# Scores and row maxima in four column strips of 32, the product with the values in two halves, and TensorE's pass loop written out

## The chip, the cores and the metric

The kernel runs on one core of a Trainium2 chip. The metric is the time of the whole program on the device in microseconds (us), the median of three runs: 4316.43 us (4314.46 to 4317.36). The engines are TensorE (PE in the rows; its weight loads are PEld), VectorE (DVE), ScalarE (ACT), GpSimd (POOL), and SyncE (SP), which issues the DMAs. In this program PE's input is in SBUF, the on-chip memory, and its output goes to PSUM, which has 8 banks of 128 partitions by 512 float32.

## The reference, cut to what matters

The layer works on x of 4 x 2048 tokens by 256. It is a feed-forward half step, an attention with 16 heads of 16, and a second half step. Only the attention is touched by the change:

```python
q = _apply_rope(q, cos, sin)
k = _apply_rope(k, cos, sin)
scores = jnp.einsum('bhqd,bhkd->bhqk', q, k) * scale
attn = jax.nn.softmax(scores, axis=-1)
ctx = jnp.einsum('bhqk,bhkd->bhqd', attn, v)
```

Batch and heads make 64 (batch, head) pairs with 2048 queries and 2048 keys each.

## The kernel before, in words

There are three phases: `project_phase` (first half step, projections, rope; tiles `a_`), `attention_phase` (tiles `b_`), `output_phase` (output projection, second half step; tiles `c_`). The change is inside the attention's PE program.

The attention runs as 64 passes. A pass m is four heads (`QUAD`) and 512 queries; four passes make a group, which has its own stacks of q and k. The softmax needs the row maxima ahead of the exponentials, so pass m+1's maxima (and the first 27 of pass m+2) are computed while pass m does its exponentials. PE therefore interleaves three kinds of work:

- a *unit* (line 993): queries as weights, 96 rows by 128 columns of bf16, against 512 keys, into one of three PSUM banks (`bank_of`, `NM = 3`). DVE reduces each bank to 128 maxima (line 1124) and frees it. There are 64 units in a pass, and before a unit PE waits until the unit three before it has been reduced.
- *scores* (line 1049): a block of 128 keys as weights, 99 rows by 128 columns of bf16, against 512 queries, into one of four banks. ACT turns two banks at once into exponentials `probs` (line 1097).
- *values* (line 1010, `add_values`): for four heads, 128 keys by 32 columns of float32 as weights (V with a column of ones) against 512 exponentials, each head into its own 32 partitions of one bank `acc`. Each of the four is recorded as two matmuls of PE, since the operands are float32.

A pass has 16 key blocks. Here a *key block* means one turn of the loop `for kb in range(KB)` in `step`: two scores, a unit, two scores, a unit, the values of the block before, two units. That order is written by hand; nothing else schedules PE. Once a pass, between two units, PE also turns a small tile of shifts (`turn`, line 1001, a 128 x 128 transpose), DVE copies it out (line 1113), and SP writes it in 12 small DMAs as extra rows of the q stack (line 924); the next pass's first scores wait for those rows (`rows_s`). The shifts come from one more DVE reduction a pass (line 1127) and five small POOL operations.

PE's passes 2 to 61 are one hardware loop of 30 turns with two passes in its body (`pe.Fori`); passes 0, 1, 62 and 63 are written out. In the loop the addresses and the values waited for come from registers, which costs PE's sequencer instructions of its own (`pe.snap`, `bass.ds` with a register). DVE and ACT have loops of the same form and SP one over groups; those stay.

Of the kernel before, what the change touches and what calls it, by code (L numbers as in the profile page):

```python
# [12 lines left out]
P = 128  # L13
BATCH, SEQ, D = 4, 2048, 256
# [7 lines left out]
CH = 512  # L22
# [3 lines left out]
QUAD = 4  # L26
GROUPS = BATCH * HEADS // QUAD
QC = SEQ // CH
KB = SEQ // P
VW = 32  # L30
# [4 lines left out]
SR = HD * len(Q_PART)  # L35
# [6 lines left out]
def wait(eng, sem, value):  # L42

    if not (isinstance(value, int) and value <= 0):
        eng.wait_ge(sem, value)
# [771 lines left out]
def attention_phase(nc, phase, w, qk_dram, v_dram, ctx_dram):  # L817
    def sb(name, shape, dt=F32):
        return phase.enter_context(nc.sbuf_tensor("b_" + name, shape, dt))

    def sem(name):
        return phase.enter_context(nc.semaphore("b_" + name))
# [35 lines left out]
    pv_s = sem("pv_done")  # L858
    user_s = sem("max_bank_ready")
# [10 lines left out]
    def bank_of(place):  # L870
        return banks[:, QUAD + 1 + place % NM, :]

    def done(n, place):

        if isinstance(n, int) and n == 0:
            return place + 1 if place < TURN else place
        if isinstance(n, int) and n == PASSES:
            return n * NU
        return n * NU + place

    def bank_free(n, place):
# [12 lines left out]

    with nc.Block() as block:
# [88 lines left out]
        @block.tensor  # L984
        def _(pe):
            pe.wait_ge(ident_s, 2)

            def unit(n, place, slot, at):

                pair, piece = divmod(place - (place > TURN), KP)  # L990
                j, tile = divmod(pair, TT)
                wait(pe, freed_s, bank_free(n, place))
                pe.matmul(bank_of(place), q_stack[0:SR, bass.ds(at + (j * SEQ + tile * P), P)],  # L993
                          k_stack[0:SR, bass.ds(slot + (j * SEQ + piece * CH), CH)],
                          start=True, stop=True).then_inc(user_s, 1)

            def turn(n):

                pe.wait_ge(parts_s, n)
                pe.wait_ge(freed_s, bank_free(n, TURN))  # L1000
                pe.transpose(bank_of(TURN)[:, 0:P // 2].bitcast(BF16), shift_parts[:, :], ident_b[:, :]).then_inc(user_s, 1)

            def add_values(m, kb):

                if kb == 0:
                    wait(pe, ctx_s, m)
                if kb % 4 == 0:
                    pe.wait_ge(v_s[kb // 4], (m // QC + 1) * 16)
                for j in range(QUAD):
                    last = pe.matmul(acc[VW * j:VW * (j + 1), :], v_sb[:, kb, j, :], probs[:, kb % 2, j, :],  # L1010
                                     start=(kb == 0), stop=(kb == KB - 1))
                last.then_inc(pv_s, 1)

            def places(n, first, end):

                if isinstance(n, int) and n == PASSES:
                    return [(n, TURN, None, None)] if first <= TURN < end else []
                slot, at = slot_of(n), slot_of(n) + (n % QC) * CH
                if not isinstance(n, int):
                    slot, at = pe.snap(slot), pe.snap(at)  # L1020
                return [(n, place, slot, at) for place in range(first, end) if place != TURN or not (isinstance(n, int) and n == 0)]

            def users(todo, count):

                while count and todo:
                    n, place, slot, at = todo.pop(0)
                    if place == TURN:
                        turn(n)
                    else:
                        count -= 1  # L1030
                        if place == 0:
                            pe.wait_ge(stack_s, (n // QC + 1) * LOADS)
                        unit(n, place, slot, at)

            def step(m):

                todo = []
                if not (isinstance(m, int) and m + 1 >= PASSES):
                    todo = places(m + 1, AHEAD, NU) + places(m + 2, 0, AHEAD)
                if isinstance(m, int) and m == 0:  # L1040
                    pe.wait_ge(ones_s, 1)
                pe.wait_ge(rows_s, (m + 1) * ROWS)
                kslot = pe.snap(slot_of(m)) if not isinstance(m, int) else slot_of(m)
                qat = pe.snap(kslot + (m % QC) * CH) if not isinstance(m, int) else kslot + (m % QC) * CH

                def scores(kb, half):

                    for j in (2 * half, 2 * half + 1):
                        last = pe.matmul(banks[:, j, :], k_stack[:, bass.ds(kslot + (j * SEQ + kb * P), P)],  # L1049
                                         q_stack[:, bass.ds(qat + j * SEQ, CH)], start=True, stop=True)  # L1050
                    last.then_inc(score_s, 1)

                for kb in range(KB):
                    s = m * KB + kb
                    wait(pe, exp_s, 2 * s - 1)
                    scores(kb, 0)
# [21 lines left out]
            add_values(PASSES - 1, KB - 1)  # L1078

        @block.scalar  # L1080
        def _(act):
# [311 lines left out]
```

## Time and profile before

| what | value |
|---|---|
| median of three runs | 4316.43 us |
| span of the profiled execution | 4315.3 us |
| PE matmul busy | 4105.1 us (95%) |
| PE weight loads busy | 1868.9 us (43%) |
| DVE busy | 3511.1 us (81%) |
| ACT busy | 2585.6 us (60%) |
| POOL busy | 567.8 us (13%) |

The profile gives no time for the profiled execution other than its span; it lies 1.1 us below the median of the runs. Busy times are unions: two matmuls that overlap count once. A matmul's row has its whole duration, from its start to its modelled end, so the next one may start long before it ends; what counts for throughput is the distance from start to start. The attention takes the stretch from about 750 to 3765 us, and PE's clock was granted in full in the passes between. "[0.84 <-DVE ...]" at the end of a row is idle time of that engine ahead of the row, and what released it.

### The profile page before, as it was taken

The numbers are of one execution on the slowest core, as the hardware profiler recorded it, in microseconds if no ns is written. First come the engines' busy times: TensorE is split into PE (matmuls) and PEld (weight loads), VectorE is DVE, ScalarE is ACT, GpSimd is POOL, SyncE is SP. The second block draws the span as 40 slices with busy tenths as digits, with TensorE's granted clock in tenths as the row PEclk, the third lists the DMA queues.
The fourth block names the chain that finished last, engine by engine and source line by source line (L and its number), as shares of the span: only waits on it lengthen the run. The fifth ranks groups of instructions, "written<-read, shape, count | busy, mean of one in ns | idle before, by whom it ended". The sixth has DMA issues, their size and how long they took to land. (4 is left out here: it accounts for less than half of the span.)

```text
span 4315.3 us, 82614 instructions
## 1 busy us (share of the span) xinstructions
PE 4105.1 (95%) x23552; PEld 1868.9 (43%) x23552; DVE 3511.1 (81%) x6453; ACT 2585.6 (60%) x3018; POOL 567.8 (13%) x971
## 2 busy tenths in 40 slices
PE   7999994999999999999999999999999999889999
PEld 6778773222222222222222222222222222278888
DVE  6888884988888888888888888888888888367676
ACT  4444441366666666666666666666666666644454
POOL 3666665000000000000000000000000000011111
PEclk9999996799999999999999999999999999999999
DMA  3232325133023030321303023030311000011111
GB/s 100 93 111 97 105 95 108 18 47 44 23 29 44 8 44 5 46 33 16 46 5 44 15 37 44 8 44 5 47 27 22 17 5 15 25 64 63 63 68 40
DMA packets 159829, 190.98 MB, mean 44 GB/s; under 512 B 22305, under 2 KB 122273, under 8 KB 159777
## 3 DMA queue, kind: packets, MB, share of 16 engines
q1 hardware_dynamic: 159776, 190.31, 20.3%
q8 instruction: 30, 0.49, 0.0%
q14 instruction: 23, 0.18, 0.0%
HBM read 113.98 MB, written 75.50 MB: 44 GB/s over the span
## 5 line engine op out<-in xcount | busy, mean ns | idle before, releaser
L1124 DVE TENSOR_REDUCE b_maxes<-b_banks 128x1 f32<-128x512 f32 x4096 | 2557.0, 684 | 424.3 <-PE b_banks L993 409.8
L1097 ACT ACTIVATE b_probs<-b_banks 128x1024 f32<-128x1024 f32 x2048 | 1984.9, 1021 | 1014.9 <-PE b_banks L1049 1014.6
L993 PE MATMUL b_banks<-b_k_stack,b_q_stack 96*128 (+1 forms) x4096 | 1424.5, 387 | 72.9 <-DMA b_k_stack<-qk_dram 40.0
L1049 PE MATMUL b_banks<-b_q_stack,b_k_stack 99*128 (+1 forms) x4096 | 1222.1, 379 | 0.8 <-ACT b_probs L1097 0.2
L1010 PE MATMUL b_banks<-b_probs,b_v 128*32 128x512 f32 x8192 | 1091.7, 605 | 0.6 <-ACT b_probs L1097 0.6
L993 PEld LDWEIGHTS b_banks<-b_k_stack,b_q_stack 96*128 (+1 forms) x4096 | 319.8, 97 | 1258.5 <-DVE b_maxes L1124 690.7
L1049 PEld LDWEIGHTS b_banks<-b_q_stack,b_k_stack 99*128 (+1 forms) x4096 | 398.5, 98 | 491.2 <-ACT b_probs L1097 25.8
L974 POOL TENSOR_TENSOR b_shift_parts<-b_shift,b_one 128x16 bf16<-128x16 f32 x64 | 14.2, 221 | 2881.8 <-DVE b_shift L1127 2881.8
L1010 PEld LDWEIGHTS b_banks<-b_probs,b_v 128*32 128x32 f32 x8192 | 161.2, 108 | 420.2 <-issue 418.2
L192 PE MATMUL a_banks<-w_w_hi,a_hT_hi 128*128 128x256 f32 x512 | 148.0, 289 | 4.4 <-DVE a_hT_lo L320 4.1
L192 PE MATMUL c_banks<-w_w_hi,c_hT_hi 128*128 128x256 f32 x512 | 145.6, 284 | 2.1 <-issue 2.1
L192 PE MATMUL a_banks<-w_w_hi,a_hT_lo 128*128 128x256 f32 x512 | 145.1, 283 | 0.0
L192 PE MATMUL a_banks<-w_w_lo,a_hT_hi 128*128 128x256 f32 x512 | 144.8, 283 | 0.0
L192 PE MATMUL c_banks<-w_w_lo,c_hT_hi 128*128 128x256 f32 x512 | 144.4, 282 | 0.0
L192 PE MATMUL c_banks<-w_w_hi,c_hT_lo 128*128 128x256 f32 x512 | 144.3, 282 | 0.0
L320 DVE TENSOR_TENSOR c_hT_lo<-c_hidden,c_hT_hi 128x512 fp32r<-128x512 f32 x128 | 88.4, 690 | 62.2 <-ACT c_hidden L313 62.2
L256 ACT ACTIVATE c_xnT_hi<-c_banks 128x512 fp32r<-128x512 f32 x32 | 17.4, 595 | 179.2 <-PE c_banks L250 179.2
L311 ACT ACTIVATE a_hT_hi<-a_banks,w_b 128x512 fp32r<-128x512 f32 x128 | 88.1, 688 | 57.4 <-PE a_banks L192 51.9
L192 PE MATMUL a_banks<-a_xnT_hi,w_w_hi 128*128 128x512 f32 x256 | 110.0, 430 | 1.9 <-DVE a_top L341 1.4
L311 ACT ACTIVATE c_hT_hi<-c_banks,w_b 128x512 fp32r<-128x512 f32 x128 | 87.9, 687 | 38.8 <-PE c_banks L192 34.1
L320 DVE TENSOR_TENSOR a_hT_lo<-a_hidden,a_hT_hi 128x512 fp32r<-128x512 f32 x128 | 87.1, 682 | 26.5 <-ACT a_hidden L313 25.4
L192 PE MATMUL c_banks<-c_xnT_hi,w_w_hi 128*128 128x512 f32 x256 | 108.3, 423 | 0.2 <-ACT c_hidden L313 0.2
(171 smaller groups left out, 4181.6 us busy)
## 6 DMA issues: line engine op xcount, KB each, us to landing
qk_dram<-a_parts SPq DMA_DIRECT2D x16, 1536.0 KB, 5.9
b_q_stack<-qk_dram SPq DMA_DIRECT2D x96, 256.0 KB, 13.3
b_k_stack<-qk_dram SPq DMA_DIRECT2D x96, 256.0 KB, 15.0
v_dram<-a_v_sb SPq DMA_DIRECT2D x16, 1024.0 KB, 4.3
b_v<-v_dram SPq DMA_DIRECT2D x64, 256.0 KB, 3.2
ctx_dram<-b_ctx_sb SPq DMA_DIRECT2D x64, 256.0 KB, 2.4
c_raw<-ctx_dram SPq DMA_DIRECT2D x16, 1024.0 KB, 5.0
b_q_stack<-b_shift_t SPq DMA_DIRECT2D x768, 1.0 KB
```

The lines of the kernel that those rows point to most:

```text
L192: last = pe.matmul(out, left(a, k), right(b, k), start=(n == 0), stop=(n == 3 * blocks - 1))
L256: act.activation(dst[0][:, k, :], f.tr[k], ACT.Copy).then_inc(sem, 1)
L311: act.activation(f.hT[0][:, b, :], f.up[b % 2], ACT.Gelu_apprx_tanh, bias=f.b1[:, b:b + 1]).then_inc(f.h_hi_s, 1)
L320: dve.tensor_tensor(f.hT[1][:, b, :], f.hidden[:, b % 2, :], f.hT[0][:, b, :].bitcast(F32), ALU.subtract).then_inc(f.h_lo_s, 1)
L974: pool.tensor_tensor(shift_parts[:, 0 * PAIRS:1 * PAIRS], shift[:, :], one[:, :], ALU.mult).then_inc(split_s, 1)
L993: pe.matmul(bank_of(place), q_stack[0:SR, bass.ds(at + (j * SEQ + tile * P), P)], k_stack[0:SR, bass.ds(slot + (j * SEQ + piece * CH), CH) ...
L1010: last = pe.matmul(acc[VW * j:VW * (j + 1), :], v_sb[:, kb, j, :], probs[:, kb % 2, j, :], start=(kb == 0), stop=(kb == KB - 1))
L1049: last = pe.matmul(banks[:, j, :], k_stack[:, bass.ds(kslot + (j * SEQ + kb * P), P)], q_stack[:, bass.ds(qat + j * SEQ, CH)], start=True, ...
L1097: act.activation(probs[:, kb % 2, 2 * half:2 * half + 2, :], banks[:, 2 * half:2 * half + 2, :], ACT.Exp, scale=SCORE_SCALE).then_inc(exp_ ...
L1124: dve.reduce_max(maxes[:, pair, piece:piece + 1], bank_of(place), axis=X).then_inc(freed_s, 1)
```

## The change

A unit and a score of 128 weight columns become four matmuls of 32 weight columns each, strip c writing partitions 32c to 32c+31 of the same bank from the same moving operand. The values of a key block are done for queries 0 to 255 and then for 256 to 511, and one of the two units that followed them now stands between the halves. PE's loop over passes is gone: the Python loop writes out all 64, so registers are not used for addresses in the PE program.

```diff
-                pe.matmul(bank_of(place), q_stack[0:SR, bass.ds(at + (j * SEQ + tile * P), P)],
-                          k_stack[0:SR, bass.ds(slot + (j * SEQ + piece * CH), CH)],
-                          start=True, stop=True).then_inc(user_s, 1)
+                for c in range(QUAD):
+                    last = pe.matmul(bank_of(place)[VW * c:VW * (c + 1), :], q_stack[0:SR, qat + VW * c:qat + VW * (c + 1)],
+                                     k_stack[0:SR, kat:kat + CH], start=True, stop=True)
+                last.then_inc(user_s, 1)
...
+                cols = slice(part * CH // 2, (part + 1) * CH // 2)
                 for j in range(QUAD):
-                    last = pe.matmul(acc[VW * j:VW * (j + 1), :], v_sb[:, kb, j, :], probs[:, kb % 2, j, :],
-                                     start=(kb == 0), stop=(kb == KB - 1))
-                last.then_inc(pv_s, 1)
+                    last = pe.matmul(acc[VW * j:VW * (j + 1), cols], v_sb[:, kb, j, :], probs[:, kb % 2, j, cols],
+                                     start=(kb == 0 and part == 0), stop=(kb == KB - 1 and part == 1))
+                if part == 1:
+                    last.then_inc(pv_s, 1)
...
-                        last = pe.matmul(banks[:, j, :], k_stack[:, bass.ds(kslot + (j * SEQ + kb * P), P)],
-                                         q_stack[:, bass.ds(qat + j * SEQ, CH)], start=True, stop=True)
+                        for c in range(QUAD):
+                            last = pe.matmul(banks[VW * c:VW * (c + 1), j, :], k_stack[:, kat + VW * c:kat + VW * (c + 1)],
+                                             q_stack[:, qat:qat + CH], start=True, stop=True)
...
-                    if kb:
-                        add_values(m, kb - 1)
-                    elif not (isinstance(m, int) and m == 0):
-                        add_values(m - 1, KB - 1)
-                    users(todo, 2)
+                    for part in range(2):
+                        if kb:
+                            add_values(m, kb - 1, part)
+                        elif not (isinstance(m, int) and m == 0):
+                            add_values(m - 1, KB - 1, part)
+                        users(todo, 1)
...
-            step(0)
-            step(1)
-            with pe.Fori(1, (PASSES - 2) // 2) as half:
-                for part in range(2):
-                    step(2 * half + part)
-            step(PASSES - 2)
-            step(PASSES - 1)
+            for m in range(PASSES):
+                step(m)
```

On PE, the second half of a key block in the loop's body before (L1049 scores, L993 unit, L1010 values; ISA and REGISTER_ALU are the sequencer's register work, `b_max_bank_freed` is the semaphore of DVE's reductions):

```order
L1049 ISA [waits b_exped]
L1049 MATMUL b_banks<-b_q_stack,b_k_stack 128x512
L1049 ISA
L1049 MATMUL b_banks<-b_q_stack,b_k_stack 128x512
L45 REGISTER_ALU
L993 ISA [waits b_max_bank_freed]
L993 MATMUL b_banks<-b_k_stack,b_q_stack 128x512
L1010 MATMUL b_banks<-b_probs,b_v 32x512 x4
L45 REGISTER_ALU
L993 MATMUL b_banks<-b_k_stack,b_q_stack 128x512 [waits b_max_bank_freed]
L45 REGISTER_ALU
L993 MATMUL b_banks<-b_k_stack,b_q_stack 128x512 [waits b_max_bank_freed]
```

The same place of a key block after (L1055 scores, L996 unit, L1014 values), followed by the turn of the shifts (L1004), as it stands once a pass:

```order
L1055 MATMUL b_banks<-b_q_stack,b_k_stack 32x512 [waits b_exped]
L1055 MATMUL b_banks<-b_q_stack,b_k_stack 32x512 x7
L996 MATMUL b_banks<-b_k_stack,b_q_stack 32x512 [waits b_max_bank_freed]
L996 MATMUL b_banks<-b_k_stack,b_q_stack 32x512 x3
L1014 MATMUL b_banks<-b_probs,b_v 32x256 x4
L996 MATMUL b_banks<-b_k_stack,b_q_stack 32x512 [waits b_max_bank_freed]
L996 MATMUL b_banks<-b_k_stack,b_q_stack 32x512 x3
L1014 MATMUL b_banks<-b_probs,b_v 32x256 x4
L1004 MATMUL b_banks<-b_ident_b,b_shift_parts 128x128 [waits b_max_bank_freed,b_shift_parts]
L996 MATMUL b_banks<-b_k_stack,b_q_stack 32x512 [waits b_max_bank_freed]
L996 MATMUL b_banks<-b_k_stack,b_q_stack 32x512 x3
```

Every matmul outside the turn now has 32 weight columns, a unit stands between the halves of the values, the semaphore waits are on the first strip of a unit or of a pair of scores, and the register rows are gone. The DVE, ACT, POOL and SP programs keep their order.

On PE, the end of the loop's body before (the last values and units of a pass, then the branch), and the first scores of the pass that is written out behind it:

```order
L1010 MATMUL b_banks<-b_probs,b_v 32x512 x4
L45 REGISTER_ALU
L993 MATMUL b_banks<-b_k_stack,b_q_stack 128x512 [waits b_max_bank_freed]
L45 REGISTER_ALU
L993 MATMUL b_banks<-b_k_stack,b_q_stack 128x512 [waits b_max_bank_freed]
L1072 REGISTER_ALU
L1072 COMPARE_AND_BRANCH
L1049 MATMUL b_banks<-b_q_stack,b_k_stack 128x512 [waits b_exped,b_shift_rows]
```

After the change no branch stands between two passes of the attention on PE.

## Rows read from the trace of the kernel before

**Rows 1.** One key block, PE by timeline: start us, us, line, tile, count

```profile
2005.51 0.38 PE L993 MATMUL b_banks<-b_k_stack,b_q_stack 96*128 x1
2005.82 1.07 PE L1010 MATMUL b_banks<-b_probs,b_v 128*32 128x512 f32 x8
2006.82 0.60 PE L993 MATMUL b_banks<-b_k_stack,b_q_stack 96*128 x2
2007.26 0.60 PE L1049 MATMUL b_banks<-b_q_stack,b_k_stack 99*128 x2
2007.70 0.38 PE L993 MATMUL b_banks<-b_k_stack,b_q_stack 96*128 x1
2007.92 0.59 PE L1049 MATMUL b_banks<-b_q_stack,b_k_stack 99*128 x2
2008.35 0.38 PE L993 MATMUL b_banks<-b_k_stack,b_q_stack 96*128 x1
2008.66 0.64 PE L1010 MATMUL b_banks<-b_probs,b_v 128*32 128x512 f32 x4
```

**Rows 2.** Busy us (x instructions) by engine, PEclk, DMA share, GB/s

```profile
857.00:903.00 46.00, 45.72 (x261) 13.56 (x257) 39.97 (x67) 31.39 (x33) 1.10 (x5) 1.00 0.62 73
1880.00:2066.00 186.00, 183.93 (x1031) 55.11 (x1030) 161.24 (x266) 126.34 (x133) 4.39 (x20) 1.00 0.19 28
```

**Rows 3.** The page's groups (section 5), DVE's reductions of the units

```profile
L1124 DVE TENSOR_REDUCE b_maxes<-b_banks 128x1 f32<-128x512 f32 x4096 | 2557.0, 684 | 424.3 <-PE b_banks L993 409.8
```

**Rows 4.** That block's values, by tile: durations min/median/max ns, first, last start

```profile
L1010 PEld LDWEIGHTS b_banks<-b_probs,b_v x8: 106/108/109, 2005.8 to 2005.9; 128*32 128x32 f32 x8
L1010 PE MATMUL b_banks<-b_probs,b_v x8: 592/604/617, 2005.8 to 2006.3; 128*32 128x512 f32 x8
```

**Rows 5.** The same key block's value weights, PEld by timeline

```profile
2005.82 0.16 PEld L1010 LDWEIGHTS b_banks<-b_probs,b_v 128*32 128x32 f32 x8 [0.42 <-issue]
```

**Rows 6.** PE by timeline where the pass's last maximum and the turn stand

```profile
1900.96 0.39 PE L993 MATMUL b_banks<-b_k_stack,b_q_stack 96*128 x1 [0.38 <-DVE b_maxes L1124]
1901.27 1.06 PE L1010 MATMUL b_banks<-b_probs,b_v 128*32 128x512 f32 x8
...
1904.11 1.06 PE L1010 MATMUL b_banks<-b_probs,b_v 128*32 128x512 f32 x8
...
1907.26 0.64 PE L1010 MATMUL b_banks<-b_probs,b_v 128*32 128x512 f32 x4
```

**Rows 7.** DVE by timeline there: the shift reduction

```profile
1901.24 0.22 DVE L1127 TENSOR_REDUCE b_shift<-b_maxes 128x16 f32<-128x64 f32 x1
```

**Rows 8.** PE by timeline over a turn of the loop (branch behind 1919.60)

```profile
1918.60 1.06 PE L1010 MATMUL b_banks<-b_probs,b_v 128*32 128x512 f32 x8
...
1920.15 0.60 PE L1049 MATMUL b_banks<-b_q_stack,b_k_stack 99*128 x2
...
1921.84 1.07 PE L1010 MATMUL b_banks<-b_probs,b_v 128*32 128x512 f32 x8
```

**Rows 9.** All turns of the shifts, by line: durations ns, first and last start

```profile
L1001 PE MATMUL b_banks<-b_ident_b,b_shift_parts x64: 221/221/266, 792.7 to 3714.2; 128*128 128x128 bf16 x64
```

**Rows 10.** DVE by timeline in the first pass's maxima, nothing else running

```profile
779.48 10.25 DVE L1124 TENSOR_REDUCE b_maxes<-b_banks 128x1 f32<-128x512 f32 x17
```

**Rows 11.** SP by timeline: the shift rows' DMAs

```profile
1906.59 8.70 SPq L924 DMA_DIRECT2D b_q_stack<-b_shift_t  x12
```

**Rows 12.** Instruction DMAs in the written-out passes 0 and 1 (811 to 903 us)

```profile
q8 instruction: 4, 0.07, 0.3%
```

**Rows 13.** The page's DMA issues (section 6), the shortest landing

```profile
ctx_dram<-b_ctx_sb SPq DMA_DIRECT2D x64, 256.0 KB, 2.4
```

**Rows 14.** PE's last transposes before the attention, by line 606

```profile
L606 PE MATMUL a_banks<-w_ident,a_qk_rot x12: 272/273/445, 704.4 to 710.2; 128*128 128x128 f32 x12
```

**Rows 15.** PE's sequencer just ahead of them, by line 604

```profile
L604 PEldq EVENT_SEMAPHORE  x2: 51/51/51, 705.1 to 709.4; - x2
```

**Rows 16.** PE's sequencer just behind them, by line 474

```profile
L474 PEldq DRAIN  x1: 1115/1115/1115, 709.5 to 709.5; - x1
```

More of the change, by code:

```diff
@@ L991, in unit @@
                 j, tile = divmod(pair, TT)
+                qat = at + j * SEQ + tile * P
+                kat = slot + j * SEQ + piece * CH
                 wait(pe, freed_s, bank_free(n, place))
-                pe.matmul(bank_of(place), q_stack[0:SR, bass.ds(at + (j * SEQ + tile * P), P)],
-                          k_stack[0:SR, bass.ds(slot + (j * SEQ + piece * CH), CH)],
-                          start=True, stop=True).then_inc(user_s, 1)
+                for c in range(QUAD):
+                    last = pe.matmul(bank_of(place)[VW * c:VW * (c + 1), :], q_stack[0:SR, qat + VW * c:qat + VW * (c + 1)],
+                                     k_stack[0:SR, kat:kat + CH], start=True, stop=True)
+                last.then_inc(user_s, 1)
             def turn(n):
@@ L1001, in turn, with add_values @@
                 pe.transpose(bank_of(TURN)[:, 0:P // 2].bitcast(BF16), shift_parts[:, :], ident_b[:, :]).then_inc(user_s, 1)
-            def add_values(m, kb):
-                if kb == 0:
+            def add_values(m, kb, part):
+                if kb == 0 and part == 0:
                     wait(pe, ctx_s, m)
-                if kb % 4 == 0:
+                if kb % 4 == 0 and part == 0:
                     pe.wait_ge(v_s[kb // 4], (m // QC + 1) * 16)
+                cols = slice(part * CH // 2, (part + 1) * CH // 2)
                 for j in range(QUAD):
-                    last = pe.matmul(acc[VW * j:VW * (j + 1), :], v_sb[:, kb, j, :], probs[:, kb % 2, j, :],
-                                     start=(kb == 0), stop=(kb == KB - 1))
-                last.then_inc(pv_s, 1)
+                    last = pe.matmul(acc[VW * j:VW * (j + 1), cols], v_sb[:, kb, j, :], probs[:, kb % 2, j, cols],
+                                     start=(kb == 0 and part == 0), stop=(kb == KB - 1 and part == 1))
+                if part == 1:
+                    last.then_inc(pv_s, 1)
             def places(n, first, end):
@@ L1018, in places @@
                 slot, at = slot_of(n), slot_of(n) + (n % QC) * CH
-                if not isinstance(n, int):
-                    slot, at = pe.snap(slot), pe.snap(at)
                 return [(n, place, slot, at) for place in range(first, end) if place != TURN or not (isinstance(n, int) and n == 0)]
@@ L1042, in step @@
                 pe.wait_ge(rows_s, (m + 1) * ROWS)
-                kslot = pe.snap(slot_of(m)) if not isinstance(m, int) else slot_of(m)
-                qat = pe.snap(kslot + (m % QC) * CH) if not isinstance(m, int) else kslot + (m % QC) * CH
+                kslot = slot_of(m)
+                qslot = kslot + (m % QC) * CH
                 def scores(kb, half):
                     for j in (2 * half, 2 * half + 1):
-                        last = pe.matmul(banks[:, j, :], k_stack[:, bass.ds(kslot + (j * SEQ + kb * P), P)],
-                                         q_stack[:, bass.ds(qat + j * SEQ, CH)], start=True, stop=True)
+                        kat = kslot + j * SEQ + kb * P
+                        qat = qslot + j * SEQ
+                        for c in range(QUAD):
+                            last = pe.matmul(banks[VW * c:VW * (c + 1), j, :], k_stack[:, kat + VW * c:kat + VW * (c + 1)],
+                                             q_stack[:, qat:qat + CH], start=True, stop=True)
                     last.then_inc(score_s, 1)
@@ L1069, in _ @@
             users(places(1, 0, AHEAD), NU)
-            step(0)
-            step(1)
-            with pe.Fori(1, (PASSES - 2) // 2) as half:
-                for part in range(2):
-                    step(2 * half + part)
-            step(PASSES - 2)
-            step(PASSES - 1)
+            for m in range(PASSES):
+                step(m)
             pe.wait_ge(exp_s, 2 * PASSES * KB)
-            add_values(PASSES - 1, KB - 1)
+            for part in range(2):
+                add_values(PASSES - 1, KB - 1, part)
         @block.scalar
```

## The prediction

> **What bounds the kernel now.** I read the page's groups first, then the busy times of a stretch of the attention, then PE's timeline in it, one key block at a time. Over four passes PE is busy 183.9 of 186 us, DVE 161.2, ACT 126.3, at a granted clock of 1.00, which is 2.4 GHz [rows 2]. DVE loses nearly all of its idle time ahead of the reductions to waits on PE's units [rows 3]. So PE's order sets the pace, and the question is what PE does with a key block.
>
> A key block is 2.84 us, from one start of the values to the next (2005.82 to 2008.66) [rows 1]. In it the reader sees two speeds. From 2007.26 to 2008.35 five matmuls of 512 columns go by in 1.09 us, 0.217 us each; their weights are loaded under the matmul ahead. Eight such (four units, four scores) are 1.74 us. Around the values it is slower. The unit at 2005.51 has the values behind it only 0.31 us later, 0.09 more than its turn; and from 2005.82 to the next unit at 2006.82 are 1.00 us, where float32 values of 512 columns, four heads side by side and two matmuls each, should take four turns of 0.217, 0.87. So 2.84 = 12 turns of 0.217 (2.61) and 0.23 at the two borders between 128-column and 32-column matmuls. "Four heads side by side" is itself read there: eight matmuls of about 0.6 us are done in 1.07 us [rows 1, 4].
>
> Passes: the 64 turns of the shifts, one a pass, lie (3714.2 − 792.7)/63 = 46.4 us apart [rows 9]. 16 key blocks of 2.84 are 45.4. The other 1.0 is three things: the block with the turn takes 3.15 (1904.11 to 1907.26), +0.31; the loop's branch makes one of 3.24 (1918.60 to 1921.84), +0.40 every second pass [rows 6, 8]; and what is left, about 0.5, I give to the block with the pass's last maximum, where PE idles 0.38 on DVE ahead of the unit at 1900.96 [rows 6].
>
> **The change part by part.**
>
> *Strips.* Units and scores go from 8 matmuls to 32 in a key block, the values from 8 to 16 of half the length. In groups of four strips these are 4 + 4 + 4 = 12 groups, each streaming as long as one turn of 512 columns. If strips of a group run side by side as the four heads do, and the next group's weights are loaded under the group ahead, a key block is 12 × 0.217 = 2.61 us, and both borders are gone: −0.23 us. The values show the second condition too: the eight weight loads of the two matmuls per head are over within 0.16 us of the values' start [rows 5], long before the second four matmuls start at 2006.3, and the eight last 592 to 617 ns with a median of 604, so four are of each kind [rows 4]. I read the longer as the first four, behind the switch, and the 25 ns as what a load costs that nothing hides.
>
> Bounds on a group. Below: 512 columns at 2.4 GHz are 0.2133 us, a key block 2.56. Above: 25 ns exposed in every group, 0.242 us, a key block 2.90. I take 0.217, since the second matmul of the values is the nearest row and shows no exposed load; both ends go into the range.
>
> *A rule against this.* Rows 4 has 106 to 109 ns for a load of 32 columns in float32. The Trainium skill (TensorEngine Tiling (Array Packing), Restrictions and Gotchas) says that column tiling excludes the fast weight load, so each strip's load would be slow where the 128-column one was fast. By that rule alone the sum keeps the 25 ns in each group, which is the upper bound above; by rows 4 and 5 it is hidden, since a load of a tenth of a microsecond lies under a stream of 0.2. The exposed load is the first rival.
>
> *The halves and the unit between them.* Cost nothing in PE's turns: two halves of 256 columns stream as long as one of 512. What they buy is even spacing: a unit every 3 groups, 0.65 us. DVE alone needs (10.25 − 0.68)/16 = 0.598 us for a unit [rows 10], 0.68 being about its mean duration [rows 3], so DVE needs 2.39 us a key block and does not become the bound. ACT's 126.3 us over four passes are 1.97 a key block, the copies of the context among them [rows 2]. With three banks a unit's bank is wanted again 1.95 us after it starts, and is reduced by about 0.4 (a matmul's own duration) + 0.68 = 1.1; so 0.85 us of slack cover the shift reduction (0.22 us, about 0.4 with what is around it, from 1901.24) [rows 7]. I let the 0.5 go. If that cover is thinner, 0.2 to 0.5 us a pass come back, 12 to 31 us in all.
>
> *The turn* stays 128 columns wide in the midst of strips, so it alone pays both borders: 0.23 plus its own 0.05, say 0.30 a pass, as now.
>
> *The loop written out.* Removes the branch, 0.20 a pass on average. The register work costs little now: pass 1, which is written out, has 261 matmuls in 46 us, and the loop 1031 in 186 [rows 2], 5.67 and 5.54 a us, so without registers and branch PE is at most 2% quicker. I take nothing beyond the branch. What it adds is instructions: 48 matmuls and 48 loads a key block instead of 16 and 16.
>
> *What is released next.* The shift rows are the tightest wait behind the turn. Turn to next pass is now 14.8 us (the turn stands one unit behind the values of 1904.11, at about 1905.3, the next scores at 1920.15) [rows 6, 8]. DVE's copy, then SP's issues from 1906.59 for 8.70 us [rows 11], then a landing of some 2.4 us, the shortest the page shows [rows 13], end 12.4 us behind the turn. With key blocks of 2.61 the five and a bit that follow the turn are 13.3 us. It stays hidden with about 0.9 to spare, and would decide only below 2.4 us a key block.
>
> **The sum.** A pass is 16 × 2.61 + 0.30 = 42.06 instead of 46.4, −4.34. Pass 63 has no units, pass 62 only 37 of them, so 62.5 passes count: −271 us. From the profiled span of 4315.3 that leaves 4044; the median of the runs lies 1.1 above its span: **4045 us**. The first and third phases do not change, nor do the first pass's 64 units, which DVE sets at 0.598 us each [rows 10].
>
> **The rivals.**
>
> *Loads are not hidden in strips.* A group costs up to 0.242, a key block 2.90, a pass 46.4 + 0.3: 4315 + 62.5 × 0.3 = 4334 with all 25 ns, and no change (4316) with 23. For: only the switch into 32 columns is seen in the trace, never a steady run of strips. Against: the second four matmuls [rows 4, 5]. Half of this rival is partial exposure, between 4130 and 4300.
>
> *The instructions do not arrive (slower).* Written out, the attention is 64 × 16 × 96 = 98,304 loads and matmuls. In passes 0 and 1, 32 key blocks of 32, 1024 instructions, came with 4 instruction packets in 0.07 MB [rows 12], so 256 a packet of about 16 KB, and the change needs 384 packets, one every 2.61 × 256/96 = 7.0 us. A whole DMA lands in 2.4 us [rows 13]; if PE asks for a packet only when the last is used up, each costs that: 384 × 2.4 = 922 us, 4967. If it asks ahead, nothing, until a landing passes 7.0 us, which the stack loads could bring about in a part of each group. Against: in passes 0 and 1 packets came too, and I see no gap of that size there. At half of the price it would be 4500.
>
> *The sequencer is too slow (slower).* 96 instructions in 2.61 us are 27 ns each. Register instructions take it some 50 ns, like the semaphore wait of 51 [rows 15]; at 50 ns a key block would be 4.8 us, and the kernel 4315 + 62.5 × (77.1 − 46.4) = 6230. Against: behind the wait at 709.4 (done after 51 ns) stand four loads and four matmuls, and the sequencer had passed all eight when its drain began at 709.5, though the last matmul started at 710.2 [rows 14 to 16]: at most 0.15 us for eight, 19 ns each. The Trainium skill (TensorE: Matmul & The Clock Gate, Part 2) gives about 62 ns per matmul where the sequencer's microcode decodes; by its figure 48 matmuls are an estimated 2.98 us a key block and the kernel near 4410. The trace speaks against that mode.
>
> **How the numbers follow.** The forecast (12 hidden turns, 3985 to 4130: from 2.56 and half of the turn's cost, to 2.69) gets 0.74; loads exposed 0.11, of it 0.06 between 4130 and 4300 and 0.05 at no change or just above; instructions late 0.10; sequencer 0.03; anything else slower 0.02. A change of 0.2%, 8.6 us, is about what a measurement here can tell from none. Faster: 0.74 + 0.06 = 0.80. Within 0.2%: 0.05. Slower: 0.15. The range reaches from 3985 to 4325, so that the cases of late or slow instructions are left out.
>
> **What would show it.** Right: PE's timeline with starts of four strips a few ns apart and groups 0.213 to 0.22 us apart, no gap of 0.09 at the values, a key block of 2.59 to 2.65, turns of the shifts 42 us apart, DVE's idle time under 0.25 us a key block. Wrong by loads: groups 0.24 apart and a key block near 2.85. Wrong by supply: the instruction queue with hundreds of packets and PE idle by "issue" about every 7 us. Wrong by DVE: units that wait for reductions at 0.6 us while PE idles, which would put the key block at 2.4 to 2.6 and make the forecast too high or show the bound I cost at nothing.

## The result, and the profile after

The changed kernel takes 4212.9 us (median of four runs, 4206.2 to 4224.67) against 4316.77 for the kernel before on the same chip, a ratio of 0.9761 with a 95% interval of 0.9742 to 0.9779. That is 104 us faster, where 271 were forecast: the time lies 168 us above the forecast. Nearly all of the forecast is in the trace, and what is missing is one term that it set to nothing, TensorE's supply of instructions.

First the profile page of the changed kernel: the instruction queue, one group of DVE's and one of PE's.

```profile
q8 instruction: 402, 6.59, 0.7%
...
L1127 DVE TENSOR_REDUCE b_maxes<-b_banks 128x1 f32<-128x512 f32 x4096 | 2659.4, 690 | 214.8 <-PE b_banks L996 209.5
...
L1055 PE MATMUL b_banks<-b_q_stack,b_k_stack 99*32 99x512 bf16 x16384 | 1317.4, 384 | 52.9 <-issue 50.3
```

The reductions' idle time is half of what [rows 3] had. New is the idle time of PE "by issue": the engine waited for nothing that the profile shows.

One key block of a pass without a stall, PE by timeline, answers to [rows 1] (start, us, line, tile, count); below it the weights of its values, PEld by timeline, which answer to [rows 5].

```profile
2002.02 0.39 PE L996 MATMUL b_banks<-b_k_stack,b_q_stack 96*32 96x512 bf16 x4
2002.24 0.61 PE L1055 MATMUL b_banks<-b_q_stack,b_k_stack 99*32 99x512 bf16 x8
2002.67 0.39 PE L996 MATMUL b_banks<-b_k_stack,b_q_stack 96*32 96x512 bf16 x4
2002.89 0.61 PE L1014 MATMUL b_banks<-b_probs,b_v 128*32 128x256 f32 x8
2003.33 0.39 PE L996 MATMUL b_banks<-b_k_stack,b_q_stack 96*32 96x512 bf16 x4
2003.54 0.61 PE L1014 MATMUL b_banks<-b_probs,b_v 128*32 128x256 f32 x8
2003.98 0.39 PE L996 MATMUL b_banks<-b_k_stack,b_q_stack 96*32 96x512 bf16 x4
2004.20 0.61 PE L1055 MATMUL b_banks<-b_q_stack,b_k_stack 99*32 99x512 bf16 x8
2004.63 0.39 PE L996 MATMUL b_banks<-b_k_stack,b_q_stack 96*32 96x512 bf16 x4
```

```profile
2002.68 0.34 PEld L1014 LDWEIGHTS b_banks<-b_probs,b_v 128*32 128x32 f32 x8
```

From the unit at 2002.02 to the same unit of the next key block at 2004.63 are 2.61 us, 12 groups of 0.217; a unit of four strips is seen to take 0.22 (2002.02 to 2002.24, 2002.67 to 2002.89), the eight matmuls of scores 0.43 and those of values 0.44, with no jump at their borders. That is the forecast's key block.

Now a pass with a stall: PE by timeline, and below it the busy times of three stretches around it (us, then busy us and instructions of PE, PEld, DVE, ACT and POOL, PEclk, DMA share, GB/s).

```profile
856.14 0.42 PE L996 MATMUL b_banks<-b_k_stack,b_q_stack 96*32 96x512 bf16 x4
856.36 0.64 PE L1014 MATMUL b_banks<-b_probs,b_v 128*32 128x256 f32 x7
863.62 0.58 PE L1014 MATMUL b_banks<-b_probs,b_v 128*32 128x256 f32 x1 [6.62 <-issue]
863.62 1.01 PE L996 MATMUL b_banks<-b_k_stack,b_q_stack 96*32 96x512 bf16 x4
864.02 1.46 PE L1055 MATMUL b_banks<-b_q_stack,b_k_stack 99*32 99x512 bf16 x8
864.87 1.04 PE L996 MATMUL b_banks<-b_k_stack,b_q_stack 96*32 96x512 bf16 x4
```

```profile
842.00:850.00 8.00, 8.00 (x152) 4.46 (x148) 8.00 (x13) 6.54 (x8) 0.00 (x0) 1.00 1.02 125
862.50:868.50 6.00, 4.88 (x48) 2.22 (x51) 2.08 (x3) 2.05 (x2) 0.00 (x0) 0.50 1.05 114
868.70:874.70 6.00, 6.00 (x112) 3.38 (x108) 5.66 (x9) 3.88 (x4) 0.00 (x0) 0.97 0.07 11
```

The stall stands between the seventh and the eighth of eight matmuls of the values. No semaphore is waited for between them, and their operands have long been there: the eighth instruction itself was missing. What ran at that time was the load of a group's stacks, 12 DMAs of 256 KB that SP issued one behind the other from 841.46; the transfer engines were full (DMA share 1.02 to 1.05) until about 868, and idle behind that (0.07). And behind the 6.62 us without work the granted clock is 0.50, the 1.2 GHz level: from 864.02 to 864.87 the eight matmuls of the scores take 0.85 us, where 0.43 is the rule. From about 869 it is granted in full again (0.97 over the stretch from 868.70).

The instruction DMAs (queue 8) show the same: first 842 to 864 us, then 2000 to 2022, without a load.

```profile
q8 instruction: 2, 0.03, 1.1%
...
q8 instruction: 3, 0.05, 0.9%
```

At one packet every 7.0 us (256 instructions, 96 of them in 2.61 us) 22 us need three. In the first stretch the two started at 844.9 and 859.6, 14.7 us apart. Moving a packet took no longer than 2.0 us anywhere in this trace; it is its start that was late. The other stalls go the same way. Between 820 and 3400 us two packets start 11.6 to 17.4 us apart 23 times, and 23 times TensorE stands still for 1.0 to 7.7 us; each of these stalls ends 2.8 to 4.0 us after the late packet has started. Six spacings of 9.2 to 10.3 us go without a stall.

What this adds up to, PE's waits from 820 to 3400 us (us in all, times, longest; of the 24 one is under 0.2 us) and the turns of the shifts, which answer to [rows 9]:

```profile
PE b_banks L1014 <- issue: 51.5, 10, 6.9
PE b_banks L1055 <- issue: 50.3, 9, 7.7
PE b_banks L996 <- issue: 9.5, 5, 3.1
...
L1004 PE MATMUL b_banks<-b_ident_b,b_shift_parts x64: 229/229/262, 790.7 to 3607.1; 128*128 128x128 bf16 x64
```

The turns lie (3607.1 − 790.7)/63 = 44.70 us apart, but no pass has that length: 15 take from 49.5 to 56.5 us, one for each of the 15 groups that is loaded while passes run, and the others 42.0 to 42.4, but for the last, 40.2, in which units are missing.

### The profile page after: what moved, and what is told of

It is laid out like the page before. It is cut to its first block and busy times, and to the rows that moved or that the text cites. A ratio compares the mean times of both kernels' runs of the same rounds, so it can differ in the third digit from the quotient of the medians.

```text
span 4204.4 us, 137559 instructions
## 1 busy us (share of the span) xinstructions
PE 3911.8 (93%) x56320; PEld 2551.3 (61%) x56320; DVE 3615.9 (86%) x6453; ACT 2587.4 (62%) x3018; POOL 567.1 (13%) x971
## 5 line engine op out<-in xcount | busy, mean ns | idle before, releaser
L1127 DVE TENSOR_REDUCE b_maxes<-b_banks 128x1 f32<-128x512 f32 x4096 | 2659.4, 690 | 214.8 <-PE b_banks L996 209.5
L996 PE MATMUL b_banks<-b_k_stack,b_q_stack 96*32 96x512 bf16 x16384 | 1760.8, 390 | 51.3 <-DMA b_k_stack<-qk_dram 40.3
L1055 PE MATMUL b_banks<-b_q_stack,b_k_stack 99*32 99x512 bf16 x16384 | 1317.4, 384 | 52.9 <-issue 50.3
L1014 PE MATMUL b_banks<-b_probs,b_v 128*32 128x256 f32 x16384 | 1316.1, 383 | 52.1 <-issue 51.5
L1014 PEld LDWEIGHTS b_banks<-b_probs,b_v 128*32 128x32 f32 x16384 | 582.5, 112 | 409.4 <-issue 65.1
L996 PEld LDWEIGHTS b_banks<-b_k_stack,b_q_stack 96*32 96x32 bf16 x16384 | 519.3, 96 | 491.2 <-issue 91.1
L1055 PEld LDWEIGHTS b_banks<-b_q_stack,b_k_stack 99*32 99x32 bf16 x16384 | 520.6, 98 | 451.1 <-issue 72.0
L256 ACT ACTIVATE c_xnT_hi<-c_banks 128x512 fp32r<-128x512 f32 x32 | 17.4, 596 | 179.0 <-PE c_banks L250 179.0
```

The lines of the kernel that those rows point to most:

```text
L256: act.activation(dst[0][:, k, :], f.tr[k], ACT.Copy).then_inc(sem, 1)
L996: last = pe.matmul(bank_of(place)[VW * c:VW * (c + 1), :], q_stack[0:SR, qat + VW * c:qat + VW * (c + 1)], k_stack[0:SR, kat:kat + CH], st ...
L1014: last = pe.matmul(acc[VW * j:VW * (j + 1), cols], v_sb[:, kb, j, :], probs[:, kb % 2, j, cols], start=(kb == 0 and part == 0), stop=(kb = ...
L1055: last = pe.matmul(banks[VW * c:VW * (c + 1), j, :], k_stack[:, kat + VW * c:kat + VW * (c + 1)], q_stack[:, qat:qat + CH], start=True, st ...
L1127: dve.reduce_max(maxes[:, pair, piece:piece + 1], bank_of(place), axis=X).then_inc(freed_s, 1)
```

## The experiments

The theory (A): the burst of 12 loads keeps instruction packets from TensorE for longer than the 7.0 us that one lasts, and each stall is followed by some microseconds at half clock; without it the forecast holds. The rivals: (A') the loss goes by the bytes loaded or by the number of bursts, not by how long a burst lasts; (B) PE waits there for data or a semaphore, not for instructions; (C) written-out code starves PE by itself, whatever the data traffic. Apart from these the forecast's other terms could be wrong as well, and hide behind the stalls. The first two runs took the burst away in different ways, a later one the strips.

Each ratio below is to the kernel before, measured on the same chip, with its 95% interval.

### Small loads

```diff
+                        if not isinstance(g, int):
+                            src, dst = src[0:1], dst[0:1]
                         sp.dma_start(dst, src).then_inc(stack_s, 16)
```

> The changed kernel, but from the fourth group on each stack load copies only the first of its 16 rows of a head, 16 KB instead of 256 KB; the count of DMAs and all waits stay, and the later groups' scores are computed from what the stacks held before. Theory A (a packet of PE's instructions lands late when the 3 MB of a stack load are queued on the same DMA engines): with the loads of 13 of 15 groups gone, PE's gaps of 6 to 8 us by 'issue' stay only at the two full loads in passes 0 and 1; 4213 falls to about 4065 us (4045 and two stalls of 10). Theory B (PE waits for data or a semaphore there, not for instructions): the waits keep their order, a stall stays in each group, 4150 us or more. Theory C (written-out code starves PE whatever the data traffic): gaps stay, 4213.

This kernel leaves out 15 of 16 rows of each later load, so those groups' scores are computed from what the stacks held before; only its time is of use.

Measured: 4063.83 us (4061.55 to 4064.5), ratio 0.9414 [0.9398, 0.9430]. PE's waits by issue, 820 to 3400 us:

```profile
PE b_banks L1016 <- issue: 12.4, 2, 6.5
```

Two stalls are left, in the two passes that still load whole stacks (groups 1 and 2). TensorE has as many instructions as in the changed kernel, and as many DMAs run; what is gone is the burst's data. B, which expected 4150 or more, and C, which expected 4213, fall.

### Paced loads

The same 12 loads with all their data, three a pass: one behind the first scores of key block 0, of 3 and of 6. (Six a pass in the first group's passes, in which two groups are loaded.) SP's loop over groups is written out for it.

```diff
...
+                        if not first <= 2 * r + which < first + count:
+                            continue
+                        if m is not None:
+                            kb = (2 * r + which - first) * 9 // count
+                            sp.wait_ge(score_s, m * KB * 2 + 2 * kb + 1)
...
+                elif g < GROUPS - 2:
+                    load_stacks(g + 2, 3 * qc, 3, m)
```

> The changed kernel with the 12 DMAs of a stack load spread over the passes of a group: three a pass, each behind a wait for the scores of key block 0, 3 or 6 of that pass (six a pass in passes 0 to 3). SP's loop over groups is written out for it. Same bytes, same computation. Theory A: one DMA of 256 KB delays an instruction packet by some 3 us, under the 7.0 us that a packet of 256 instructions lasts, so no gap is left: 4045 to 4065 us, the key blocks all at 2.61. Theory A' (it is the bytes, not the burst: each byte of load costs PE its share): the loss is the same in total, 4190 to 4215. Theory B: 4213.

Measured: 4045.8 us (4043.99 to 4052.91), ratio 0.9376 [0.9360, 0.9391]: the forecast's time to a microsecond. Busy times from 820 to 3400 us, of the changed kernel and of this one; and this one's turns:

```profile
820.00:3400.00 2580.00, 2468.66 (x44106) 1411.21 (x44102) 2404.81 (x3787) 1811.99 (x1893) 63.70 (x290) 0.98 0.21 32
```

```profile
820.00:3400.00 2580.00, 2580.00 (x47145) 1558.86 (x47141) 2563.71 (x4046) 1935.38 (x2023) 67.50 (x305) 1.00 0.14 33
...
L1011 PE MATMUL b_banks<-b_ident_b,b_shift_parts x64: 229/229/265, 795.2 to 3445.3; 128*128 128x128 bf16 x64
```

No idle time at all, a clock of 1.00. (3445.3 − 795.2)/63 is 42.07; without the last pass, which is shorter (40.4), the passes lie between 42.0 and 42.4 and at 42.09 on average, where 42.06 was forecast. The two rows also split what the burst costs. In the same 2580 us the changed kernel does 3039 matmuls fewer, which at this kernel's rate is 3039/47145 × 2580 = 166 us. Of them 2580 − 2468.66 = 111 are idle; the other 55 are work that took longer. Most of that is the half clock behind the stalls: by the trace's clock records PE was busy for 94 us of this stretch at a granted clock of 0.50, which costs half of them, 47. Where the other 8 went isn't shown.

### A control: SP's loop written out, the burst kept

```diff
...
-            with sp.Fori(1, GROUPS - 2) as g:
+            for g in range(1, GROUPS - 2):
                 load_stacks(g + 2)
```

> Control for the paced kernel: the changed kernel with SP's loop over groups written out, and the 12 DMAs of a stack load still issued in one burst. Theory A (the burst starves PE's instruction packets): as the changed kernel, 4195 to 4230 us, with a pass of some 50 to 56 us in each group. Rival (the paced kernel gained from SP's written-out program, not from the pacing): 4046 us.

Measured: 4227.7 us (two runs, 4226.0 to 4229.4), ratio 0.9795 [0.9775, 0.9814]. It stands still by issue 25 times and 122 us between 820 and 3400, the changed kernel 24 times and 111, and it is no faster. So it was the pacing that brought the 167 us, not SP's program.

### How long may a burst be?

Two bursts of six loads a group, and four bursts of three, both from the paced kernel by the key block that a load waits for:

```diff
-                            kb = (2 * r + which - first) * 9 // count
+                            kb = 0
...
-                elif g < GROUPS - 2:
-                    load_stacks(g + 2, 3 * qc, 3, m)
+                elif g < GROUPS - 2 and qc % 2 == 0:
+                    load_stacks(g + 2, 3 * qc, 6, m)
```

The second hunk is in the kernel with two bursts alone.

> The paced kernel with a stack load in two bursts of six DMAs (1.5 MB each), behind the first scores of the first and the third pass of a group. If what counts is whether a packet of instructions lands within the 7.0 us that the one before lasts (theory A), half a burst gives a delay of about half of the 10 us or more that the full one shows: at or under 7, so at most a short stall of 1 to 2 us twice a group, 4046 to 4100 us. If the loss goes with the bytes or with the number of bursts (A'), it is as large as with one burst or larger: 4190 to 4350.

> As the paced kernel (4045.8 us), but the three stack loads of a pass go out together, behind the first scores of the pass: four bursts of 0.79 MB a group, where the kernel with two bursts of 1.57 MB a group measured 4190.8 us. There a burst moved about 115 GB/s, all 16 transfer engines nine tenths busy, for some 13 us (six landings, 9.0 to 10.8 us median), and TensorE stood still 1.3 to 6.4 us behind every one of them; a single load landed in 4.1 us. Theory A (TensorE has some 7 us of instructions ahead, and stands still for what a burst lasts beyond that): three loads are at the transfers 0.79 MB / 115 GB/s = 6.8 us, so no stall or one of under 0.5 us: 4046 to 4075 us. Theory A' (what is lost goes by the bytes loaded in any burst, whatever its length; the two kernels with bursts lost about 125 and 112 us of gaps between them): 56 bursts of some 1.8 us and as much of half clock behind them, 4150 to 4200 us.

Measured: two bursts 4190.84 us (two runs, 4189.64 to 4192.04), ratio 0.9709 [0.9690, 0.9729]; four bursts 4052.17 us (4050.16 to 4057.75), ratio 0.9389 [0.9373, 0.9405]. The first missed what I had expected under A: halving the burst gave back 22 of the 167 us, as the rival A' had it. I had set the border too high. The second then told the two apart: with the same bytes in bursts of half that length the loss is gone, which A' did not have. The rows are DMA issues from 900 to 3400 us (KB each, median us from issue to landing) and PE's waits by issue from 820 to 3400: of the changed kernel (its waits stand above), of two bursts, of four, and the loads of the paced kernel, which has no waits.

```profile
b_k_stack<-qk_dram SPq DMA_DIRECT2D x80, 256.0 KB, 15.8
b_q_stack<-qk_dram SPq DMA_DIRECT2D x79, 256.0 KB, 13.8
```

```profile
b_q_stack<-qk_dram SPq DMA_DIRECT2D x81, 256.0 KB, 9.0
b_k_stack<-qk_dram SPq DMA_DIRECT2D x81, 256.0 KB, 10.8
...
PE b_banks L1062 <- issue: 51.1, 14, 5.9
PE b_banks L1021 <- issue: 40.1, 12, 6.0
PE b_banks L1003 <- issue: 4.6, 3, 2.2
```

```profile
b_q_stack<-qk_dram SPq DMA_DIRECT2D x81, 256.0 KB, 6.6
b_k_stack<-qk_dram SPq DMA_DIRECT2D x81, 256.0 KB, 7.0
...
PE b_banks L1021 <- issue: 2.4, 3, 0.9
PE b_banks L1062 <- issue: 0.4, 1, 0.4
```

```profile
b_q_stack<-qk_dram SPq DMA_DIRECT2D x83, 256.0 KB, 4.1
b_k_stack<-qk_dram SPq DMA_DIRECT2D x83, 256.0 KB, 4.1
```

Read downwards: loads that land in 14 to 16 us go with 111 us of stalls, in 9 to 11 with 96, in 6.6 to 7.0 with 3, in 4.1 with none. The break lies between 7.0 and 9.0, and the border that the prediction had written down, a landing of 7.0 us, stands at its lower edge. That is partly luck: the prediction meant the landing of an instruction packet, and these are landings of loads. Nearer to the cause is the spacing of the instruction packets: at most 8.8 us from start to start in the paced kernel, 11.4 with four bursts, up to 17.6 with two. Over the border two short bursts are nearly as dear as one long: more stalls (29 waits against 24), each shorter. It is not sharp: in the first group's passes the kernels with two and with four bursts load six at once, and lose 1.4 us or less to each.

### Units back to 128 columns

The paced kernel, with one matmul for a unit again, so that units and their neighbours change widths eight times a key block.

```diff
-                for c in range(QUAD):
-                    last = pe.matmul(bank_of(place)[VW * c:VW * (c + 1), :], q_stack[0:SR, qat + VW * c:qat + VW * (c + 1)],
-                                     k_stack[0:SR, kat:kat + CH], start=True, stop=True)
-                last.then_inc(user_s, 1)
+                pe.matmul(bank_of(place), q_stack[0:SR, qat:qat + P], k_stack[0:SR, kat:kat + CH],
+                          start=True, stop=True).then_inc(user_s, 1)
```

> The paced kernel with the units back at 128 columns, so that every unit stands between two borders of the tile width: 8 borders a key block. If a border costs what the kernel before shows for its two (0.23 us, 0.115 each), a key block is 2.61 + 0.92 = 3.53 us and the kernel some 4050 + 62.5 x 16 x 0.92 = 4970 us. If what went away with the strips was something else (the uneven place of the units, the register work), a key block stays near 2.61 to 2.84 and the kernel at 4050 to 4300.

Measured: 4941.88 us (two runs, 4941.75 and 4942.0), ratio 1.1447 [1.1424, 1.1470]. PE by timeline:

```profile
2001.35 0.39 PE L1002 MATMUL b_banks<-b_k_stack,b_q_stack 96*128 96x512 bf16 x1
2001.67 0.62 PE L1060 MATMUL b_banks<-b_q_stack,b_k_stack 99*32 99x512 bf16 x8
2002.22 0.39 PE L1002 MATMUL b_banks<-b_k_stack,b_q_stack 96*128 96x512 bf16 x1
```

A unit takes 0.32 to the scores behind it and these 0.55 to the next unit, 0.87 where strips have 0.65. The whole pass is 56.32 us: (56.32 − 42.09)/16/8 = 0.111 us a border, against the 0.23/2 that the prediction read at the values [rows 1]. The Trainium skill (TensorEngine Tiling (Array Packing), Key Properties) says that a change of the tiling mode drains TensorE; the 0.11 us more at each border fit that, though the rows, whose ends are modelled, don't show the drain itself. So strips pay here because all three kinds of work use them: with the units alone at 128 columns the kernel is slower than the one before.

### The turn in two strips

DVE's copy of the turned tile reads float32 here; that line of the edit is not shown.

```diff
-                pe.transpose(bank_of(TURN)[:, 0:P // 2].bitcast(BF16), shift_parts[:, :], ident_b[:, :]).then_inc(user_s, 1)
+                for c in range(2):
+                    last = pe.matmul(bank_of(TURN)[VW * c:VW * (c + 1), 0:P], shift_parts[:, VW * c:VW * (c + 1)], ident_b[:, :],
+                                     start=True, stop=True)
+                last.then_inc(user_s, 1)
```

> The paced kernel with the turn of the shifts done as two matmuls of 32 columns against the identity (float32 in PSUM, the copy by DVE converts), so that no 128-column matmul is left in the attention. If the turn's 0.30 us a pass are its two borders (0.23) and its own length, the two strips cost about 0.06 and a pass falls from 42.08 to about 41.85: 63 x 0.23 = 14 us, 4031 us. If the turn waits on DVE or on its bank instead, nothing: 4046.

Measured: 4038.16 us (4035.73 to 4041.38), ratio 0.9355 [0.9340, 0.9371]. It is the fastest kernel of all, 7.6 us below the paced one, half of what I expected; the intervals of the two ratios overlap, though no run of the one is as slow as any of the other. PE by timeline, the paced kernel first, then this one:

```profile
1636.67 0.61 PE L1021 MATMUL b_banks<-b_probs,b_v 128*32 128x256 f32 x8
1637.22 0.23 PE L1011 MATMUL b_banks<-b_ident_b,b_shift_parts 128*128 128x128 bf16 x1
1637.38 0.40 PE L1003 MATMUL b_banks<-b_k_stack,b_q_stack 96*32 96x512 bf16 x4
```

```profile
1635.01 0.65 PE L1024 MATMUL b_banks<-b_probs,b_v 128*32 128x256 f32 x8
1635.45 0.23 PE L1012 MATMUL b_banks<-b_ident_b,b_shift_parts 128*32 128x128 bf16 x2
1635.57 0.40 PE L1003 MATMUL b_banks<-b_k_stack,b_q_stack 96*32 96x512 bf16 x4
```

From values to unit are 0.71 us with the wide turn, 0.56 with the narrow: the border ahead is gone (0.55 to 0.44), but the narrow turn itself takes 0.12, more than the 0.05 that its 128 columns are worth. Over a pass 0.125 us are gained (42.088 and 41.963 on average), and 62.5 × 0.125 = 7.8 is what the runs show. Why the narrow turn takes 0.12 isn't settled.

### The values whole

The paced kernel with the values in one piece of 512 columns and both units behind them.

```diff
-                cols = slice(part * CH // 2, (part + 1) * CH // 2)
-                for j in range(QUAD):
-                    last = pe.matmul(acc[VW * j:VW * (j + 1), cols], v_sb[:, kb, j, :], probs[:, kb % 2, j, cols],
-                                     start=(kb == 0 and part == 0), stop=(kb == KB - 1 and part == 1))
                 if part == 1:
-                    last.then_inc(pv_s, 1)
+                    return
+                for j in range(QUAD):
+                    last = pe.matmul(acc[VW * j:VW * (j + 1), :], v_sb[:, kb, j, :], probs[:, kb % 2, j, :],
+                                     start=(kb == 0), stop=(kb == KB - 1))
+                last.then_inc(pv_s, 1)
```

> The paced kernel with the values of a key block whole again (512 queries) and both units behind them; strips and written-out loop stay. The halves were costed at nothing for PE's turns: 12 groups remain, so 2.61 us a key block and 4046 us if DVE keeps up with units 0.65, 0.65, 1.1 and 0.2 us apart. Where the even spacing is what hides the shift reduction, 0.2 to 0.5 us a pass come back: 4059 to 4077. If the halves carry the gain of the change (rival), a key block goes back towards 2.84 and the kernel over 4200.

Measured: 4055.71 us (4052.79 to 4057.89), ratio 0.9398 [0.9382, 0.9413]. PE's only wait from 820 to 3400 us:

```profile
PE b_banks L1003 <- DVE b_maxes L1134: 11.2, 61, 0.2
```

The wait is back, once a pass and 0.18 us long, just under the 0.2 to 0.5 that I expected; the full passes take 42.27 instead of 42.09. The halves and the unit between them are what takes it away, worth 10 us of the 271: by the ratios alone, whose intervals overlap, it can't be told, by the rows it can.

### Only the loop written out

The kernel before, units, scores and values as they were, with PE's loop written out.

```diff
...
-            with pe.Fori(1, (PASSES - 2) // 2) as half:
-                for part in range(2):
-                    step(2 * half + part)
-            step(PASSES - 2)
-            step(PASSES - 1)
+            for m in range(PASSES):
+                step(m)
```

> The kernel before with PE's pass loop written out and nothing else: units and scores at 128 columns, the values whole, stack loads in one burst. A key block has 32 loads and matmuls instead of 96, so a packet of 256 instructions lasts 2.84 x 8 = 22.7 us. Theory A: a landing of some 12 us under a stack load is hidden, no gap by 'issue' over 1 us; only the branch goes, 60 passes x 0.2 us: 4300 to 4306 us. Theory C (written-out code starves PE by itself): gaps at the stack loads here too, 4310 to 4400.

Measured: 4291.92 us (4291.12 to 4292.3), ratio 0.9941 [0.9925, 0.9958]; I had expected 4300 to 4306. The turns and the only waits of PE from 820 to 3400 us, and the busy times of that stretch, of the kernel before and of this one:

```profile
L1002 PE MATMUL b_banks<-b_ident_b,b_shift_parts x64: 221/222/266, 792.1 to 3688.7; 128*128 128x128 bf16 x64
...
PE b_banks L995 <- DVE b_maxes L1123: 7.9, 46, 0.2
PE b_banks L995 <- DMA b_q_stack<-qk_dram: 1.7, 10, 0.2
```

```profile
820.00:3400.00 2580.00, 2551.67 (x14284) 764.10 (x14280) 2236.65 (x3669) 1753.05 (x1834) 61.48 (x280) 1.00 0.20 29
```

```profile
820.00:3400.00 2580.00, 2566.12 (x14408) 765.59 (x14407) 2253.05 (x3700) 1767.96 (x1850) 61.50 (x280) 1.00 0.20 31
```

A full pass takes 46.03 us, 0.41 less than before (46.43), twice what I took for the branch. But that is not all branch and registers: PE's idle time falls from 28.3 to 13.9 us (2580 less 2551.67 and 2566.12), 0.26 a pass, and in the kernel before it all stands ahead of units that wait for DVE. So the loop alone brought half of the wait that I had given to the spacing of the units; why, this run doesn't show. The burst of loads is here as well (landings 13.5 to 15.0 us), and no wait by issue: with 32 instructions in a key block of some 2.84 us a packet lasts 23 us, longer than the burst. C expected gaps here, and falls once more.

## Why the prediction came out as it did

**The step that failed** is "The instructions do not arrive". The prediction named the mechanism, counted the packets (384, one every 7.0 us; the page has 402 in all) and wrote down the condition: "nothing, until a landing passes 7.0 us, which the stack loads could bring about in a part of each group". It then left this at nothing in the sum, and priced the rival only for every packet late, 922 us, or half of that, with a chance of 0.10. The middle case, late during the bursts alone, was never priced. Its price is what was measured: 15 bursts, each with one or two stalls of 1 to 8 us, 111 us between 820 and 3400, and 55 us behind them, mostly at half clock, together 166 against the 168 that are missing. The condition, too, was put in the wrong place: no packet took over 2.0 us to move in this trace, and it is the start of a packet that came late. The rows for a price were there. The page of the kernel before had the landing of these loads (15.0 us for the k stack, over twice 7.0), and [rows 2] show the transfers of pass 1 at a share of 0.62. What I held against the rival, that no gap was to be seen in the written-out passes [rows 12], says nothing: there a packet lasted some 23 us.

The Trainium skill (Runtime: NRT & Kernel Launch, Instruction fetch mechanics) says that the sequencer fetches the next block of 256 instructions by a DMA queue of its own while it executes the present one, and that the cost of crossing into it is mostly hidden. The traces agree outside the bursts: the paced kernel crosses as often and does not idle. In a burst they do not.

**What came out as forecast.** The key block: 2.61 us. Twelve groups of 0.217, loads of 32 columns hidden: the first rival, with 25 ns exposed in a group, would have given 2.90. The turn, 0.30 a pass: 42.09 − 16 × 2.61 = 0.33. DVE does not become the bound, and the wait at the pass's last maximum is gone. The shift rows stay hidden. The sequencer is not too slow: 96 instructions pass in 2.61 us.

**What was right by luck.** The forecast took away 0.20 a pass for the branch and about 0.5 for the last maximum's wait, and gave the whole wait to the even spacing of the units. A full pass fell from 46.43 to 42.09: 16 × 0.23 = 3.68 of it at the borders, which leaves 0.66 where the two terms have 0.70. The sum came out, the shares did not: the loop alone, written out, took away 0.41, of it 0.26 of the wait, and without the halves a wait of 0.18 comes back.

**What would have been read wrongly.** One of the signs that I named for a late supply was idle time every 7 us. It came in clusters instead, once a group; turns of the shifts 44.7 us apart on average would have looked like a key block of 2.77, which no pass has.

**What stays open.** The runs show that the burst's data delay the start of an instruction packet, not by which way. The Trainium skill (DMA: Bandwidth & Descriptors, Queues, rings and completion order) says that each transfer engine takes turns between the queues that have work for it, one whole packet at a time. No run here shows which part of the 14.7 us between two packets was waiting for such a turn and which was a request made late. Nor was it tried whether the loads do less harm from another engine's queue.

## What to carry to other kernels

When a change multiplies an engine's instructions, work out how long one instruction packet lasts (256 instructions at the new rate) and set it beside the longest landing of any burst of DMAs in the same stretch; where the landing is the longer, expect a stall in each burst and half clock behind it, and spread the burst. It is a rule of thumb: these runs tried bursts beside two packet lengths, 7.0 us, where landings of 9 to 16 stalled and of 7.0 hardly did, and 23, where 13.5 to 15.0 did not. A rival whose condition is met in a part of the time needs a price for that part. Changes of the weight tile's width cost 0.11 us each, so strips pay when all neighbours have them.

## What the runs showed of the hardware

- In the 23 stalls of the changed kernel between 820 and 3400 us TensorE ran dry 10.8 to 15.0 us after the start of the last packet before the gap; at a packet every 7.0 us that is 1.5 to 2.1 packets, this one among them. Packets at most 11.4 us apart (four bursts) went nearly unnoticed, with waits of 0.9 us or less.
- An instruction packet that starts late costs twice: the idle time, and slower work behind it, mostly at a granted clock of 0.50, which here is half again of the idle time (55 us beside 111).
- 32-column loads in three mixed kinds of work (bf16 of 96 and 99 rows, float32 of 128) stay hidden under groups of 0.217 us, though a value's load takes 110 ns.
